# A four-layer graph network: extra-tile steps of two instead of eight in layer 0, a row ring of 14 groups instead of 7 in layer 3

### What does this kernel compute?

```python
def reference(x, src, dst, edge_attr, edge_weight, ...):
    edge_index = jnp.stack([src, dst])
    x = _layernorm(x + L0(x, weight, edge_weight, src, dst, edge_type))   # relational: 16 weights
    x = _layernorm(x + L1(x, edge_index, w1, b1, w2, b2))                 # two GCN convolutions
    x = _layernorm(x + L2(x, edge_index, edge_attr, ...))                 # edge MLP, node MLP
    x = _layernorm(x + L3(x, edge_index, W, att_src, att_dst, bias))      # attention, 4 heads
    return x

def L0(h, weight, norm, src, dst, rel_type):
    transformed = jnp.einsum('ni,rio->rno', h, weight)
    return jax.ops.segment_sum(transformed[rel_type, src] * norm, dst, num_segments=N)

def L3(x, edge_index, W, att_src, att_dst, bias):        # loop edges are added to edge_index
    h = (x @ W).reshape(N, HEADS, OUT_CH)
    e = leaky_relu(einsum(h, att_src)[src] + einsum(h, att_dst)[dst])
    e_exp = jnp.exp(e - segment_max(e, dst)[dst])
    out = segment_sum(h[src] * (e_exp / segment_sum(e_exp, dst)[dst])[:, :, None], dst)
    out = relu(out.reshape(N, HEADS * OUT_CH) + bias)
    return out / jnp.maximum(norm(out), 1e-12)
```

### Which lines change?

In layer 0, FEW goes from 8 to 2: a step loads, builds and multiplies two additional tiles. The number of steps before a window no longer fits into the packed word and is loaded from a row of its own, inside the branch that has steps. In layer 3 the ring has 14 groups in place of 7: seven lie in `near_ring`, six in the part of `acc` where the nodes' own rows lay, one in `last_ring`. The own rows, which are also in memory as `attention_table`, are loaded from there into the arena as soon as the attention weights are done and the arena is free.

```diff
-LAPS = 7
+LAPS = 14
-FEW = 8
+FEW = 2
...
@@ transform_by_relation, pack_plans: the steps before a window get a row of their own
-                link(dve.tensor_copy(before_i[:, 0, :], steps[:, 1, :]))
-                link(dve.tensor_single_scalar(before_i[:, 0, :], before_i[:, 0, :], 6, ALU.logical_shift_left))
-                link(dve.tensor_single_scalar(before_i[:, 1, :], plan_row[:, :, 0], 20, ALU.logical_shift_left))
-                link(dve.tensor_tensor(st.window_plans[:], before_i[:, 0, :], before_i[:, 1, :], ALU.bitwise_or))
+                dve.tensor_copy(st.window_before[:], steps[:, 1, :])
+                link(dve.tensor_single_scalar(st.window_plans[:], plan_row[:, :, 0], 9, ALU.logical_shift_left))
...
@@ adjacency_plans
-    return [(field(word, 0, 6, -(-NT // FEW)), field(word, 6, 14, 16383), field(word, 20, 9, NT - VISITS)) for word in words]
+    return [(field(word, 0, 9, -(-NT // FEW)), field(word, 9, 9, NT - VISITS)) for word in words]
+
+def few_before(nc, eng, st, window):
+    value = eng.value_load(st.window_before[0:1, bass.ds(window, 1)]) & 65535
+    return eng.snap(nc.s_assert_within(value, 0, 65535, skip_runtime_bounds_check_because="it is masked"))
...
@@ layer0_edges, count (tensor) and build_few (vector)
-                few, before, _ = plan
+                few, _ = plan
                 with pe.If(few > 0):
+                    before = few_before(nc, pe, st, q)
...
-                    few, before, first = windows[h]
+                    few, first = windows[h]
                     with dve.If(few > 0):
+                        before = few_before(nc, dve, st, 2 * g + h)
...
@@ layer3_attention
-        ring = sb("ring", [P, LAPS * GROUP, D])
+        near_ring, last_ring = sb("near_ring", [P, LAPS // 2 * GROUP, D]), sb("last_ring", [P, GROUP, D])
+        home = st.acc[:, 0:(LAPS // 2 - 1) * GROUP * D].rearrange("p (k f) -> p k f", f=D)
+        rings = [near_ring[:, GROUP * lap:GROUP * (lap + 1), :] for lap in range(LAPS // 2)] + \
+            [home[:, GROUP * lap:GROUP * (lap + 1), :] for lap in range(LAPS // 2 - 1)] + [last_ring[:]]
...
-        arena = sb("arena", [P, ARENA])
+        arena = st.arena
...
+            sp.wait_ge(turned_out, 2 * TURNS)
+            sp.dma_start(arena[:, 0:NL * D].rearrange("p (w f) -> p w f", w=NL), st.gat_rows.rearrange("(w p) f -> p w f", p=P)
+                         ).then_inc(own_in, 16)
+            sp.wait_ge(own_in, 16)
...
-                g, k = t // GROUP, t % (LAPS * GROUP)
+                g = t // GROUP
                 if g >= LAPS and t % GROUP == 0:
                     pool.wait_ge(folded, g - LAPS + 3)
-                pool.indirect_dma_start(ring[:, k, :], None, st.gat_rows,
+                pool.indirect_dma_start(rings[g % LAPS][:, t % GROUP, :], None, st.gat_rows,
...
@@ layer3_end
-        own = st.acc[:, 0:NL * D].rearrange("p (w f) -> p w f", w=NL)
+        own = st.arena[:, 0:NL * D].rearrange("p (w f) -> p w f", w=NL)
```

More of the change, by code:

```diff
@@ L347, in transform_by_relation @@
         plan_i = sb("plan_i", [NG, 2, 2], I32)
-        plan_row, steps, before_i = sb("plan_row", [1, 2 * NG, 2], I32), sb("steps", [1, 3, 2 * NG], F32), sb("before_i", [1, 2, 2 * NG], I32)
+        plan_row, steps = sb("plan_row", [1, 2 * NG, 2], I32), sb("steps", [1, 3, 2 * NG], F32)
         split, split_f = sb("split", [P, 2, NT], I32), sb("split_f", [P, 2, NT], F32)
@@ L522, in fetch_visit @@
                 word = dve.value_load(st.window_plans[0:1, bass.ds(q, 1)])
-                first = nc.s_assert_within((word >> 20) & 511, 0, NT - VISITS, skip_runtime_bounds_check_because="packed so")
+                first = nc.s_assert_within((word >> 9) & 511, 0, NT - VISITS, skip_runtime_bounds_check_because="packed so")
                 for a, table in enumerate((st.src_key, st.dst_key)):
@@ L2170, in layer3_attention @@
         arrived = [sem(f"arrived{u}") for u in range(LAPS)]
+        own_in = sem("own_in")
         block = ctx.enter_context(nc.Block())
@@ L2373, in scatter @@
                     rows_k = slice(REACH * k, REACH * (k + 1))
-                    pe.matmul(slot_sum[h][rows_k, 0:D], near_hot[:, GROUP * h + k, :], ring[:, GROUP * (u % LAPS) + k, :],
+                    pe.matmul(slot_sum[h][rows_k, 0:D], near_hot[:, GROUP * h + k, :], rings[u % LAPS][:, k, :],
                               start=True, stop=True).then_inc(scattered, 1)
@@ L2385, in scatter @@
                         for k in range(GROUP):
-                            pe.matmul(x_total[:, 0:D], x_onehot[:, k, :], ring[:, GROUP * (u % LAPS) + k, :],
+                            pe.matmul(x_total[:, 0:D], x_onehot[:, k, :], rings[u % LAPS][:, k, :],
                                       start=(k == 0), stop=(k == GROUP - 1))
@@ L2527, in weigh @@
                 dve.sem_inc(turn, 1)
-                value = ring[:, GROUP * lap:GROUP * (lap + 1), :].rearrange("p k (a c) -> p k a c", a=HEADS)
+                value = rings[lap].rearrange("p k (a c) -> p k a c", a=HEADS)
                 dve.tensor_tensor(value, value, weights[:, bass.ds(g * GROUP, GROUP), 0:HEADS].unsqueeze(3).broadcast_to(
@@ L2689, in layer3 @@
     layer3_maxima(nc, st)
-    layer3_attention(nc, st)
-    layer3_end(nc, st, ins)
+    with ExitStack() as ctx:
+        st.arena = ctx.enter_context(nc.sbuf_tensor("l3_arena", [P, ARENA], F32))
+        layer3_attention(nc, st)
+        layer3_end(nc, st, ins)
     layer_norm(nc, st, "ln4_", st.acc, ACC, column=NL * D)
@@ L2785, in build @@
             st.fine_start = mid("fine_start", [P, 2 * NG])
-            st.window_plans = mid("window_plans", [1, 2 * NG], I32)
+            st.window_plans, st.window_before = mid("window_plans", [1, 2 * NG], I32), mid("window_before", [1, 2 * NG], I32)
             with ExitStack() as early:
```

### What does the profiler show before the change?

One profiled execution on the slowest core, in us unless ns is written; L12 is line 12 of the kernel. 1 busy time (PEld: TensorE's weight loads), 2 busy tenths in 40 slices (PEclk: granted clock), 3 DMA queues, 4 the chain that ended last, 5 costly groups with the idle time before them and its releaser, 6 DMA issues. The chain is left out here.

```text
span 3600.3 us, 54843 instructions
## 1 busy us (share of the span) xinstructions
PE 2705.7 (75%) x11786; PEld 1470.3 (41%) x11787; DVE 1715.8 (48%) x4568; ACT 939.3 (26%) x1995; POOL 1211.4 (34%) x1194
## 2 busy tenths in 40 slices
PE   5999666666649999997879999989927964444440
PEld 2444222222118888886423333348813212222220
DVE  3444566676671000002148888841175766444437
ACT  1222245544431111000235555543301002111111
POOL 0000366656620000000137777720013004777760
PEclk9999766776779999999989999999968985555555
DMA  4343544434434333442369999940005441333331
GB/s 153 150 172 157 191 139 163 161 131 136 155 118 150 128 120 118 147 161 76 126 214 262 265 261 264 263 113 0 0 9 158 127 108 50 99 99 99 99 91 37
DMA packets 208500, 492.23 MB, mean 137 GB/s; under 512 B 52941, under 2 KB 89684, under 8 KB 201701
## 3 DMA queue, kind: packets, MB, share of 16 engines
q0 software_dynamic: 69056, 205.60, 19.4%
q1 hardware_dynamic: 128068, 222.10, 19.2%
q10 hardware_dynamic: 11104, 61.94, 4.2%
HBM read 369.77 MB, written 119.73 MB: 136 GB/s over the span
## 5 line engine op out<-in xcount | busy, mean ns | idle before, releaser
L1149 PE MATMUL l_summed<-acc,l_counts 128*128 128x256 f32 x2500 | 553.9, 380 | 33.4 <-DMA l_counts<-adjacency_table 33.4
L2241 POOL DMA_INDIRECT l3a_ring<-attention_table,src x392 | 412.1, 1051 | 441.9 <-PE l3a_bank L2401 232.5
L1149 PEld LDWEIGHTS l_summed<-acc,l_counts 128*128 128x128 f32 x2500 | 472.6, 191 | 96.6 <-DMA l_counts<-adjacency_table 33.8
L1390 POOL DMA_INDIRECT l2e_from_src<-message_src_table,src x392 | 381.1, 972 | 271.3 <-POOLq L1386 103.3
L769 POOL DMA_INDIRECT l_ring<-relation_table,src_type x392 | 386.7, 987 | 227.3 <-ACT l_rows L798 146.0
L1564 PE MATMUL l2e_edge_sum<-l2e_w_mix,l2e_mix 128*128 128x512 f32 x776 | 361.5, 609 | 25.5 <-DMA l2e_w_mix<-message_dst_table 25.5
L389 PE MATMUL rel_pair<-rel_weights,rel_x_t 128*128 128x512 f32 x832 | 358.9, 594 | 21.5 <-DMA rel_x_t<-in_x_t 21.5
L1399 ACT ACTIVATE l2e_hidden<-l2e_hidden 128x512 f32<-128x512 f32 x392 | 241.1, 630 | 251.2 <-DVE l2e_hidden L1470 251.0
L1470 DVE TENSOR_TENSOR l2e_hidden<-l2e_edge_sum,l2e_from_src 128x512 f32<-128x512 f32 x392 | 253.0, 686 | 10.1 <-PE l2e_edge_sum L1564 4.7
L389 PEld LDWEIGHTS rel_pair<-rel_weights,rel_x_t 128*128 128x128 f32 x832 | 158.6, 191 | 221.0 <-issue 220.7
L2374 PE MATMUL l3a_bank<-l3a_ring,l3a_near_hot 128*32 128x256 f32 x784 | 105.9, 630 | 190.1 <-DVE l3a_ring L2529 186.4
(11 more groups left out here) (367 smaller groups left out, 3536.3 us busy)
## 6 DMA issues: line engine op xcount, KB each, us to landing
l_counts<-adjacency_table SPq DMA_DIRECT2D x250, 320.0 KB, 5.1
relation_table<-acc ACTq DMA_DIRECT2D x26, 2048.0 KB, 6.4
adjacency_table<-l_counts SPq DMA_DIRECT2D x25, 1600.0 KB
l3a_row_bytes<-edge_byte_table SPq DMA_DIRECT2D x98, 192.0 KB, 3.2
l2e_dst_all<-dst_by_group_table SPq DMA_DIRECT2D x98, 128.0 KB
l2e_mix<-in_edge_attr_t SPq DMA_DIRECT2D x98, 128.0 KB
l2e_w_mix<-message_dst_table SPq DMA_DIRECT2D x98, 128.0 KB
message_src_table<-l2t_rows SPq DMA_DIRECT2D x26, 256.0 KB
```

What stands on the lines that cost most here:

```text
L1149: last = pe.matmul(bank[:, 0:D], counts[:, n % KEPT, b, :], st.acc[:, of:of + D], start=(b == 0), stop=(b == NL - 1))
L1390: pool.indirect_dma_start(from_src[:, k, :], None, st.src_rows, bass.IndirectOffsetOnAxis(ap=st.src[:, t:t + 1], axis=0)).then_inc(src_in[ ...
L2241: pool.indirect_dma_start(ring[:, k, :], None, st.gat_rows, bass.IndirectOffsetOnAxis(ap=st.src[:, t:t + 1], axis=0)).then_inc(arrived[g % ...
```

### What were the times without the change?

| | |
|---|---|
| time, median of 3 runs | 3609.42 us (3605.57 to 3614.18) |
| the profiled execution's own time | 3601.83 us |
| its span in the profile | 3600.3 us |
| busy: PE, DVE, ACT, POOL | 75%, 48%, 26%, 34% of the span |
| edge loop of layer 0, first to last gather issued (L769) | 412.9 to 1025.2 us, 392 gathers |
| gathers of layer 3 (L2241) | 2736.3 to 3498.5 us, 392 gathers, 412.1 us busy |

### Did it help?

The edit saved 1.5% of the run time.

The changed kernel took 3558.01 us, median of 4 runs (3552.78 to 3561.86), against 3611.09 us before, 4 runs beside it. The ratio is 0.9854, 95% interval 0.9835 to 0.9872: about 53 us, or 1.5%, faster.

The account below looks back on a forecast made before the run. The prediction took layer 3's loop to be bound by gathers, and layer 0's extra-tile steps to hold TensorE waiting on VectorE's one-hots. Its sum was 3609 - 27 (layer 0) - 36 (layer 3) = 3546 us, range 3515 to 3582.

Parts of the forecast that it names:

- 27 us from layer 0: Layer 0's edge loop: steps of two tiles in place of eight take 27 us off the extra-tile steps' about 40 us.
- 36 us from layer 3: Layer 3's loop: 28 gathers moved into GpSimd's idle time save 37 us, less 1 us charged for the reload.
- 28 x 1.34 us = 37 us, less 1 us: Layer 3's loop: 28 gathers move ahead at 1.34 us each; 1 us is charged for reload and earlier gathers' traffic.
- The reload of the own rows: Start of layer 3's loop: hidden, with 14 groups ready and DMA engines about a third busy; 1 us charged with gather traffic.
- 2.7 us of the loop for a step of eight: Layer 0's edge loop: each extra-tile step costs about 2.7 us, the 15 steps about 40 us.
- The register load in the branch: Layer 0's extra-tile steps: an extra load per step, for which a little less than three quarters was taken off, 27 us.
- three quarters of 40: Layer 0: steps of two keep a quarter of the about 40 us; slightly less than the rest, 27 us, was taken off.
- The way to the other side: Layer 0's loop: TensorE's clock falls from 0.69 to 0.72 to 0.50, some 80 us longer, about 3625 us; slower: chance 0.03.

### Why was the prediction right, and where its sizes were off?

The prediction said faster, by 63 us to 3546 us, with 27 us from layer 0 and 36 us from layer 3. Measured were 53 us, to 3558 us. **The main cause of the gain** is two savings that add up. In layer 0 each of the 15 extra-tile steps builds and multiplies two tiles in place of eight: the kernel with layer 0's part alone is 25 to 26 us faster (3587.1 against 3613.05 us). In layer 3, 28 more gathers run ahead of the loop that they bound: with layer 3's part alone it is 28 to 30 us faster (3583.1 against 3610.82 us).

**Layer 3: the mechanism was right.** The prediction said that the gathers bound this loop, that GpSimd stood idle for 232 us ahead of it with a full ring, and that a longer ring moves 28 gathers into that idle time. The profile after shows the idle time at 179 us and the loop 34.5 us shorter. With the ring of 14 groups kept, but groups 7 to 13 gathered only from the loop's start on, 30 us were lost again (3587.8 us), and the loop took 504 us as it does with the short ring. So it is the earlier start that pays, not the longer ring.

**Layer 3: the size was off.** The prediction took 28 x 1.34 us = 37 us, less 1 us: it assumed that the loop's mean time per gather goes away with each gather. It does not. In every profile GpSimd issues the loop's gathers back to back, 0.30 us apart; one takes 0.95 us, which makes 1.25 us, and what is left of the 1.34 is delay by VectorE's weighing of the groups, shown below. The weighings, 98 of them, stay in the loop whatever the ring, so 28 gathers are worth 28 x 1.25 = 35 us, and the delays grew besides. In the three profiles with the short ring (before, layer 0's part alone, and the change with its gathers held back to seven groups) all that the loop's gathers took above 0.946 us adds up to 29 to 34 us, in the five with the long ring to 33 to 40 us, 5 us more in the mean. That leaves 30 us; the loops take 505.2 and 475.5 us in the mean, 30 us apart. A single pair of profiles can't show this: before and after differ by 34.5 us, the kernels with layer 0's part alone and with layer 3's part alone by 29.1 us. The windows of the changed kernel show when a gather is slow (busy columns PE, PEld, DVE, ACT, POOL):

```profile
3050.00:3100.00 50.00, 31.73 (x250) 15.57 (x249) 31.63 (x57) 8.44 (x27) 39.56 (x35) 0.50 0.32 91
...
3200.00:3250.00 50.00, 22.42 (x164) 10.79 (x164) 20.84 (x39) 5.68 (x19) 38.69 (x38) 0.50 0.35 99
```

While rows lie ready, VectorE works faster (31.6 against 20.8 us of 50), and GpSimd gets only 35 gathers out in 50 us, at 1.13 us each. When the ring has run empty, 38 at 1.02 us. A ring twice as long doubles the lead that the consumers first work off, and the gathers are slow as long as that lasts: VectorE first waits for gathered rows 49 us into the loop before and 148 us into it after. What VectorE does to them is seen in the timeline of POOL and of line L2543, the weighing of a group:

```profile
3058.01 0.94 POOL L2255 DMA_INDIRECT acc<-attention_table,src  x1 [0.30 <-issue]
3058.93 1.23 DVE L2543 TENSOR_TENSOR l3a_near_ring<-l3a_near_ring,l3a_weights 128x1024 f32<-128x1024 f32 x1
3059.25 1.72 POOL L2255 DMA_INDIRECT acc<-attention_table,src  x1 [0.30 <-issue]
...
3065.96 1.22 DVE L2543 TENSOR_TENSOR l3a_near_ring<-l3a_near_ring,l3a_weights 128x1024 f32<-128x1024 f32 x1
3066.36 1.65 POOL L2255 DMA_INDIRECT acc<-attention_table,src  x1 [0.30 <-issue]
3068.31 0.95 POOL L2255 DMA_INDIRECT l3a_last_ring<-attention_table,src  x1 [0.30 <-issue]
```

The two gathers shown that start while a weighing runs take 1.72 and 1.65 us and end about 0.8 us after the weighing does (3060.97 against 3060.16 us, 3068.01 against 3067.18); their neighbours take 0.95. So it is throughout: of the 336 gathers in this loop, the 97 that start during a weighing take 0.94 to 1.97 us, and none of the others takes more than 1.02 us. The 66 above 1.2 us all end 0.81 to 0.83 us after the weighing. The Trainium skill, page "SBUF — State Buffer", section "Who interferes with whom", says that a VectorE instruction with two inputs in SBUF contends with a GpSimd instruction that reads SBUF. The trace agrees: the weighing has two such inputs, and the gather takes its row numbers from the tile `src` in SBUF. That it is this lock and no other was not tried.

**The reload of the own rows is hidden**, as forecast: in the first 140 us of the loop, where it falls, VectorE has no wait for gathered rows. It was not run without the reload.

**Layer 0: right, but its size came out partly by luck.** The prediction took 2.7 us of the loop for a step of eight, 40 us for all 15, and 13 us of it to stay with steps of two. With the steps left out altogether the kernel takes 3544 us. Against that, steps of eight with the old packing of the plan words cost 39 us (3583 us, measured with layer 3's part alone) and the steps of two of the change 14 us (3558 us), where the forecast left 13. With the new packing, steps of eight cost more: put back into the changed kernel they made it 3594.5 us, 51 us above the one without steps. So the shorter unpacking of the plan words alone gains nothing. Smaller steps gain with either packing, 16 us with the old (3583.1 to 3567.0 us) and 36 us with the new: the old packing is enough for 16 of the 25 to 26 us, and why the rest comes only with the new one is open. The register load in the branch was counted as a cost; a kernel without it took 3567 us and was not faster, so nothing was to be had there.

The luck lies in the turns of the loop, once every eight groups. The time from one group's addition to `acc` (`acc<-l_total,l2g_this_window,acc`) to the next, and from the first gather to the first of them, divides the loop of each profile into 98 pieces. Before to after, the 86 pieces without a turn went from 510 to 474 us, 36 us less, which is more than the 27 us taken off and more than three quarters of 40; without any steps they take 462 us. With the old packing in both, smaller steps take them from 518 to 480 us, 39 us less, so there too it is the step's size that counts. The twelve with a turn (the last is the loop's end) went from 120 to 135 us, which the prediction did not have; 7 of these 15 us fall to the three turns beside a step. The other profiles agree: 120 to 124 us at the turns with steps of eight, 134 to 143 us with steps of two or none, whichever the packing. A step was priced too low, and the turns took back about what that missed.

Less came back than VectorE was relieved of. The windows view of both loops, before and after:

```profile
412.90:1025.20 612.30, 395.79 (x1840) 127.75 (x1840) 414.85 (x1794) 292.83 (x675) 385.69 (x391) 0.70 0.44 147
```

```profile
414.00:1005.60 591.60, 381.32 (x1756) 118.58 (x1756) 376.35 (x1622) 292.70 (x675) 383.77 (x392) 0.68 0.46 152
```

VectorE's busy time fell by 38.5 us, the loop by 20.7; the other 18 us became idle time of VectorE. Nearly all of it stands in front of one line, the first operation of VectorE for a group, with no releaser that the profile shows; most of that is the turns. The waits of VectorE in this stage, of before and of after:

```profile
DVE l_fold L962 <- issue: 100.4, 52, 7.0
```

```profile
DVE l_fold L968 <- issue: 119.7, 56, 8.2
```

**The way to the other side did not come.** The prediction feared that TensorE's granted clock, with less work, would fall to the 0.50 of layer 3, its level of 1.2 GHz. The mean of the loop of layer 0 went from 0.70 to 0.68, a mixture of the levels of 1.2 and 2.4 GHz as before. Its price of 80 us was not worked out: 63 us more of TensorE's work in 240 us would be up to 160 us over the loop.

### What carries over to other kernels?

When a gather engine stands idle ahead of a loop that its gathers bound, each gather moved forward is worth its time in the loop, but only as far as the ones left behind keep their pace: read their duration at a time when the consumers run at full speed, and leave out of a gather's price what other work of the loop adds to its mean. A rare branch that works in fixed blocks should have blocks of the size that the data needs; here most of eight tiles were padding, and 15 such steps cost 39 us, against 14 us with steps of two. What is taken off a busy engine comes back in the time only if no other gap of the loop grows: compare its busy time and the loop's length before and after.

### What did the runs show of the hardware that was not expected?

Once in every trip of layer 0's loop (eight groups, some 49 us) TensorE and VectorE start late, with no releaser in the profile. The timeline of the changed kernel at one such turn:

```profile
516.17 0.49 PE L839 MATMUL l_counted<-l_dst_hot,l_src_hot 128*128 128x400 bf16 x1 [3.42 <-issue]
...
521.57 0.29 DVE L968 TENSOR_TENSOR l_fold<-iota,l2g_slot_row 128x128 f32<-128x128 f32 x1 [7.32 <-issue]
521.96 1.20 PE L885 MATMUL l_total<-l_slots,l_fold 128*128 128x257 f32 x2 [2.38 <-issue]
```

VectorE stood for 7.3 us, and TensorE, 3.4 us late itself, then stood another 2.4 us until VectorE's `l_fold` was written. There are 11 such turns: VectorE's gaps of over 2 us in front of `l_fold`, nearly all of them at these turns, add up to 69 to 71 us in the kernels with steps of eight and to 81 to 91 us in those with steps of two or none. The Trainium skill, page "Runtime: NRT & Kernel Launch", section "Instruction fetch mechanics", says that a taken branch to code outside the current window stalls the engine until it is fetched. That the gaps lie at the loop's turn agrees, and so does the queue for instructions: it starts two transfers of 8 KB within this gap, at 516.9 and 519.5 us, 4.7 and 2.1 us before VectorE goes on, and at the next two turns the second one starts 2.1 and 2.0 us before it. The trace does not say for which engine they are; no run here shows that they are such fetches, or why the gaps grew.
